# Attention stage: queries on partitions in the value products, with the softmax sums as extra columns

**Profiler page.** How to read it: one execution, slowest core, us unless ns; L and a number is a source line. 1 busy time by engine, 2 the same in 40 slices (tenths; PEclk the granted TensorE clock), 3 DMA queues, 4 the chain that set the end, 5 groups by cost and what they waited for, 6 DMA issues and landing times. The chain is left out here.

```text
span 1845.1 us, 33311 instructions
## 1 busy us (share of the span) xinstructions
PE 1522.8 (83%) x10392; PEld 916.8 (50%) x10392; DVE 1463.3 (79%) x2711; ACT 1173.9 (64%) x1916; POOL 1093.5 (59%) x724
## 2 busy tenths in 40 slices
PE   4998899998888877888888888888888477787866
PEld 2444444444444434555555555555555266665652
DVE  4788888787888756888889888888889378788757
ACT  3556555555556537888788887888888355555534
POOL 3555555555555537878878787787878433333300
PEclk8999989999999996888788887888878698989978
DMA  4555555666555578555565555555555312121002
GB/s 133 158 172 155 171 155 169 177 186 194 181 154 164 153 227 170 137 138 145 139 152 137 136 146 141 149 137 143 144 143 132 111 50 68 45 60 54 2 1 91
DMA packets 275110, 245.50 MB, mean 133 GB/s; under 512 B 22832, under 2 KB 245040, under 8 KB 274992
## 3 DMA queue, kind: packets, MB, share of 16 engines
q1 hardware_dynamic: 274992, 244.05, 48.3%
HBM read 159.56 MB, written 84.41 MB: 132 GB/s over the span
## 5 line engine op out<-in xcount | busy, mean ns | idle before, releaser
L991 POOL TENSOR_TENSOR s_z<-s_a,s_dtb 128x1024 f32<-128x1024 f32 x256 | 596.3, 2364 | 8.4 <-DMA s_dtb<-dt 8.4
L1016 PE MATMUL s_U<-s_dtx,s_bd 32*128 32x256 f32 x2048 | 334.1, 449 | 103.5 <-DVE s_h L1182 71.4
L328 POOL TENSOR_TENSOR m_hid<-m_hb,m_cb 128x512 f32<-128x512 f32 x128 | 201.6, 1575 | 277.9 <-DVE m_hb L681 277.9
L1167 DVE TENSOR_TENSOR s_a<-s_h,s_dA 128x512 f32<-128x512 f32 x512 | 326.8, 679 | 34.0 <-ACT s_dA L1106 33.2
L1016 PEld LDWEIGHTS s_U<-s_dtx,s_bd 32*128 32x128 f32 x2048 | 198.9, 207 | 209.9 <-DVE s_h L1182 121.3
L1106 ACT ACTIVATE s_dA<-s_z 128x512 f32<-128x512 f32 x512 | 286.3, 592 | 11.9 <-DVE s_a L1167 6.1
L1182 DVE TENSOR_TENSOR s_h<-s_a,s_U 128x512 f32<-128x512 f32 x460 | 293.3, 677 | 0.0
L1098 ACT ACTIVATE s_z<-s_z 128x1024 f32<-128x1024 f32 x256 | 267.0, 1043 | 5.2 <-POOL s_z L991 5.2
L550 ACT ACTIVATE m_sl<-m_gu 128x512 f32<-128x512 f32 x144 | 85.7, 595 | 226.0 <-PE m_gu L386 225.7
L1060 PE MATMUL s_Y<-s_h,s_cd 128*32 128x256 f32 x2048 | 187.0, 529 | 0.2 <-DVE s_h L1182 0.2
L385 PE MATMUL m_gu<-m_xnT,m_gate_w 128*128 128x512 f32 x288 | 160.2, 640 | 0.0
(11 more groups left out here) (180 smaller groups left out, 2728.5 us busy)
## 6 DMA issues: line engine op xcount, KB each, us to landing
m_cb<-cs SPq DMA_DIRECT2D x64, 512.0 KB, 8.4
bcd<-m_bcd SPq DMA_DIRECT2D x32, 1024.0 KB, 12.0
s_dtb<-dt SPq DMA_DIRECT2D x256, 128.0 KB, 2.9
s_dtx<-dtx SPq DMA_DIRECT2D x128, 128.0 KB, 3.0
s_bd<-bcd SPq DMA_DIRECT2D x128, 128.0 KB, 3.1
s_cd<-bcd SPq DMA_DIRECT2D x256, 64.0 KB, 2.9
G<-m_G SPq DMA_DIRECT2D x16, 512.0 KB, 3.0
xc<-m_xc SPq DMA_DIRECT2D x16, 512.0 KB, 11.7
```

What stands on the lines that cost most here:

```text
L328: pool.tensor_tensor(hid[:, s], hb[:, s], cb[:, p, j], ALU.mult).then_inc(hid_ok.sem, 1)
L991: pool.tensor_tensor(z[:, t % ZR].rearrange("p (n d) -> p n d", n=4), a16[:], dtb[:, j % RING, t % 4].unsqueeze(1).broadcast_to([P, 4, DI] ...
L1016: mm = pe.matmul(U[:, t % 2, n // 2, n % 2 * DI:(n % 2 + 1) * DI], bd[r, s, q, n % 2 * P:(n % 2 + 1) * P], dtx[r, s, q], start=True, stop= ...
L1167: v.tensor_tensor(a[:, at], h[:, (t - 1) % HR, at], dA[:, at], ALU.mult).then_inc(v_ok.sem, 1)
```

**Old kernel.**

- median of 3 runs: 1850.32 us (1845.96 to 1851.58)
- profiled execution, its own time: 1846.92 us, span 1845.1 us
- VectorE busy, whole span: 1463.3 us, 79%
- TensorE busy, whole span: 1522.8 us, 83%
- granted TensorE clock, mean: 0.874 of full speed (2.4 GHz)
- attention stage: about from 1457 us to the end
- start of the value products, one body to the next: 1593.08, 1611.35, 1629.73, 1647.91, 1668.03 us
- value products of a half, first half of the next body: 2.02 us in most bodies, 3.75 or 3.76 us in five, 2.48 and 2.53 us in two
- the four sum products of a half (L1443): 0.64 us
- the 32 context products of a half (L1448): 0.74 us
- reciprocal (L1603): 57.8 us in 33 instructions

**Computes.**

```python
def _mha_residual(x, Wq, Wk, Wv, Wo, num_heads):
    q = (x @ Wq).reshape(*lead, S, num_heads, hd)
    k = (x @ Wk).reshape(*lead, S, num_heads, hd)
    v = (x @ Wv).reshape(*lead, S, num_heads, hd)
    scores = jnp.einsum('...qhe,...khe->...hqk', q, k) * scale
    attn = jax.nn.softmax(scores, axis=-1)
    ctx = jnp.einsum('...hqk,...khe->...qhe', attn, v)
    return x + ctx.reshape(*lead, S, D) @ Wo

chunks = _mha_residual(xn.reshape(B, nC, CHUNK, D), Wq_l, Wk_l, Wv_l, Wo_l, 16)
summaries = chunks.mean(axis=2)
global_ctx = _mha_residual(summaries, Wq_g, Wk_g, Wv_g, Wo_g, 16)
s = (chunks + global_ctx[:, :, None, :]).reshape(B, S, D)
g = silu(ternary_linear(xn))
x = x + s * g
```

**Change tried.** The operands of the context products change places: the turned exponentials are the stationary operand and the values the moving one, so that queries lie on partitions. The values' tile gets four more columns per product (`CW` = 36), which hold `vmask` and are written once at the start; each product so gives 32 context columns and 4 sums, one for each head j. The products with `osum`, and `osum` with its load, go. The reciprocal is taken of 8 x 4 = 32 columns, the multiplication reads it broadcast over 8 columns, and a transpose of 32 x 32 blocks over 256 columns, with a semaphore wait ahead of it, turns the result into `ctxT`.

```diff
+    CW = CH + 4
-        osum = sb("osum", [P, CH])
-        vb = sb("vb", [P, 2, HC * G, CH])
+        vb = sb("vb", [P, 2, HC * G, CW])
-        rden = sb("rden", [P, HT])
+        rden = sb("rden", [P, HC, 4])
+        ctx_q = sb("ctx_q", [P, HT])
-        C = ps("C", [P, 2, HT])
+        C = ps("C", [P, HC, CW])
+        nm_ok = cnt("nm_ok", 2)
-                 (vmask[:], "vmask"), (osum[:], "osum"), (bmask[:], "bmask")]
+                 (vmask[:], "vmask"), (bmask[:], "bmask")]
@@ contexts (TensorE)
-                for g in range(G):
-                    a = slice(32 * g, 32 * g + 32)
-                    pe.matmul(C[a, 1].rearrange("p (c q) -> p c q", q=CH), osum[:], eT[:, hf, :, g], start=True,
-                              stop=True)
                 for c in range(HC):
                     for g in range(G):
                         a = slice(32 * g, 32 * g + 32)
-                        mm = pe.matmul(C[a, 0, c * CH:(c + 1) * CH], vb[:, hf, c * G + g], eT[:, hf, c, g],
-                                       start=True, stop=True)
+                        mm = pe.matmul(C[a, c], eT[:, hf, c, g], vb[:, hf, c * G + g], start=True, stop=True)
@@ start of the stage (ScalarE)
+            act.activation(vb[:, :, :, CH:].rearrange("p h c j -> p (h c) j"),
+                           vmask[:].unsqueeze(1).broadcast_to([P, 2 * HC * G, 4]), ACT.Copy)
@@ normalise (VectorE)
-                v.reciprocal(rden[:], C[:, 1]).then_inc(rd_ok.sem, 1)
+                v.reciprocal(rden[:], C[:, :, CH:]).then_inc(rd_ok.sem, 1)
                 v.wait_ge(rd_ok.sem, rd_ok.at(k, hf + 1))
-                v.tensor_tensor(ctxT[:, hf], C[:, 0], rden[:], ALU.mult).then_inc(ctx_ok.sem, 1)
+                v.tensor_tensor(ctx_q[:].rearrange("p (c j e) -> p c j e", j=4, e=8),
+                                C[:, :, 0:CH].rearrange("p c (j e) -> p c j e", e=8),
+                                rden[:].unsqueeze(3).broadcast_to([P, HC, 4, 8]), ALU.mult).then_inc(nm_ok.sem, 1)
+                v.wait_ge(nm_ok.sem, nm_ok.at(k, hf + 1))
+                v.transpose(ctxT[:, hf], ctx_q[:]).then_inc(ctx_ok.sem, 1)
```

More of the change, by code:

```diff
@@ L1740, in constants @@
             "vmask": (row[:, None] // 32 == head).astype(np.float32),
-            "osum": (row[:, None] // 32 == np.arange(32) // 8).astype(np.float32),
             "bmask": bmask.astype(np.float32),
```

**Estimate beforehand.** The prediction took a loop through VectorE, ScalarE and TensorE to set each attention body, with VectorE waiting before the maxima. It set 17 us lost to TensorE's clock against 9 us gained: 1858 us, range 1839 to 1871.

**Effect.** The kernel now needs 0.93% more time.

The changed kernel takes 1866.81 us (median of 5 runs, 1861.36 to 1868.36), where the kernel before took 1850.04 us beside it (1844.44 to 1851.58): a ratio of 1.0093, 95% interval 1.0072 to 1.0115. It is 16.8 us slower. The profiled execution has a span of 1861.8 us, 16.7 us more than before.

What follows compares the result with a forecast made beforehand.

Steps and rivals of the forecast that it cites:

- The reciprocals lie beside the loop: Attention bodies, VectorE: both reciprocals are off the loop that sets a body, so some 2.1 us saved mostly becomes waiting.
- the new turn: VectorE, each half: the added transpose, a quarter of the 1.23 us one, was to cost about 0.35 us.
- the small reciprocal: VectorE, each half: the reciprocal of an eighth of the columns was to cost about 0.3 us instead of 1.75 us.
- The two gains: Last body with global half, about 4 us, and shorter normalising of x, 5 us: 9 us gained in all.
- The last body and the global half: End of the stage, where reciprocals do lie on the chain: about 4 us gained.
- The other gain: Normalising x on VectorE: GpSimd's sums come 2 us earlier, 1.77 us goes towards 1.10 us, 0.4 us a body, 5 us.
- The clock: TensorE ahead of the value products: falls in some twelve bodies, not six of fourteen; 2.4 us each, 17 us with later falls.
- later falls: TensorE's clock in the bodies: falls come later and reach further into the scores, 3 us lost.

**Why the direction of the prediction was right and its size wrong.**

**The main cause.** The change takes four products with the 0/1 matrix out of each half, 0.64 us of TensorE's work. Those of one half stood in the stretch ahead of the next body's value products, in which TensorE has little to do while ScalarE copies queries and keys. Without them the granted clock falls from 2.4 to 1.2 GHz in every body, and the value and score products behind that stretch, which are on the loop that sets a body, take 3.76 and about 2.9 us instead of 2.02 and 1.95 us. Putting only four such products per half back, unused, took the changed kernel from 1866.8 to 1837.1 us; filling the gap ahead of the value products with 1.98 us of unused products took it to 1831.1 us, with a granted clock of 0.97 over 260 us of the stage where the changed kernel has 0.85. The products of both halves were put back together, so it isn't shown that those in the thin stretch alone decide.

**The reciprocals lie beside the loop.** So the prediction had it, and for the bodies of the changed kernel it held. The loop runs over the maxima, differences, normalising x, the turn, the exponentials, the copies of queries and keys, the values and the scores. VectorE lost about 1 us per half, and its wait for the scores went from 1.50 us to 6.34 us in a body. An unused reciprocal of 0.94 us per half, added to the changed kernel, moved it from 1866.8 to 1869.4 us only. But lying beside the loop is not the same as being without effect on it. With the four products of each half in place, the same added reciprocal moved the kernel from 1837.1 to 1848.0 us, so there VectorE's sooner end is worth some 11 us between the medians. The prediction put the new turn at 0.35 us and the small reciprocal at 0.3 us; they took 0.45 and 0.35 us.

**The two gains.** Both are there, and both were put a little high. The last body and the global half were put at 4 us and gave 3.4 us (80.9 us from the last value products on, before 84.3 us); with the unused reciprocal in the changed kernel that stretch took 84.2 us again, so this gain is VectorE's. The other gain was a shorter normalising of x, because GpSimd's sums end sooner, put at 0.4 us a body and 5 us in all (0.4 us in fourteen bodies are 5.6 us). In nine of fourteen bodies before, the four operations of the normalising ran into GpSimd's last sum; they took 1.15 to 2.06 us and ended 0.85 or 0.86 us behind that sum each time. In the other five they took 1.10 or 1.11 us, and in every body of the changed kernel 1.11 or 1.12 us. The longest of before, with the value products of its body and the sum that it ran into:

```profile
1686.31 2.48 PE L1428 MATMUL a_V<-a_w,a_x 128*128 128x128 f32 x16 [0.48 <-issue]
...
1693.96 1.27 POOL L1389 TENSOR_TENSOR a_x<-a_x_in,a_so_in 128x512 f32 x1 [0.28 <-POOL a_so_in L1386]
1694.02 2.06 DVE L1631 TENSOR_SCALAR a_xn<-a_x,a_mv,a_rstd 128x128 f32 x4
```

Over fourteen bodies the normalising fell from 19.3 to 15.5 us, 3.7 us in all or 0.27 us a body. It goes into a body one for one: with the four products back alone, bodies at full clock and with a normalising of 1.11 us take 17.64 and 18.02 us in turn (in the longer ones 3.8 us instead of 3.4 us lie between the starts of the maxima and of the normalising), and 17.52 us at the end. The eight bodies before whose value products took 2.02 us are these times plus what their normalising took beyond 1.11 us, within 0.1 us (17.86 us with a normalising of 1.34 us, 18.27 us with 1.76 us). The Trainium skill, page "SBUF — State Buffer", sections "SBUF: two separate sides" and "Who interferes with whom", says that VectorE and GpSimd share one pair of ports as an exclusive lock, which `tensor_scalar` can need. The trace agrees: in those nine bodies the normalising ended when GpSimd's sum had ended, plus 0.85 or 0.86 us.

**The clock, the step that failed in size.** The prediction had the clock fall in 12 of 14 bodies instead of 6, at 2.4 us each and 3 us for later falls, so 17 us lost and 9 us gained, 8 us slower in all (1858 us). The fourteen bodies would take 248.6 us without any fall and with a normalising of 1.11 us: seven of 17.64 us, five of 18.02 us and two of 17.52 us. The changed kernel takes 283.5 us for them, so the clock costs it 34.9 us. The kernel before takes 263.5 us, 14.9 us more than 248.6 us, of which 3.7 us are the longer normalising and 11.2 us the clock. So the clock costs 24 us more, not 17 us, by two errors of about 3 us each:

- What the kernel before already lost was put too high, at 6 x 2.4 = 14 us instead of 11 us. Only four of the six falls were full, with value products of 3.75 or 3.76 us; they cost their bodies 2.2 to 2.5 us. In the other two the value products took 2.53 and 2.48 us and the scores stayed at 1.95 us; these cost 0.9 and 1.0 us, and the prediction took them for full ones.
- It fell in all fourteen of these bodies, not in twelve, if in the first two only for part of the value products (3.38 and 2.91 us). With 2.5 us a body that is 34.9 us, where twelve falls and the 3 us come to 32 us.

That falls would come later and reach further into the scores held: these take 2.72 to 3.17 us behind value products of 3.75 or 3.76 us, before 2.50 to 2.76 us. In all the clock cost 23.7 us, and 3.7 and 3.4 us of gains stand against it, which leaves 16.6 us of the 16.7 us between the two profiled executions. These terms are shares of one measured difference, so that they add up is no test of them. The normalising's share is tested by the eight bodies at full clock, and the clock's share is what is left. The range, 1839 to 1871 us, held the 1866.8 us; the forecast difference, 8 us, was less than half of the measured one.

**The clock's two levels.** The stretches under value products of 3.76 us stand at a granted clock of 0.50, those under products of 2.02 us at 1.00, as here in the kernel before, under value products that began at 1611.35 us (the granted clock is the third number from the end):

```profile
1611.00:1613.00 2.00, 1.65 (x15) 1.68 (x16) 1.97 (x6) 0.25 (x1) 0.00 (x0) 1.00 0.00 0
```

The Trainium skill, page "TensorE: Matmul & The Clock Gate", Part 1 ("What's actually happening"), has it that the clock knows only two states, 1.2 and 2.4 GHz, with nothing between; by that rule the 3.76 and 2.02 us are the two states of the same sixteen instructions, and the trace agrees.

**What to carry to other kernels.**

Work on TensorE that looks like waste can be what holds its clock. Before taking products out of a thin stretch, look at the granted clock behind that stretch: if some repetitions already fall to 0.50 there, fewer products can make it more, and the price is paid by the dense products that follow. The gain of such a change is had by taking it together with filler: here the new form with 1.98 us of unused products per body took 1831.1 us, 0.9% less than before, where the new form alone took 0.9% more. And before shortening an instruction of the engine that looks fullest, see whether that engine waits somewhere in every repetition: VectorE's wait of 1.50 us said that the loop ran elsewhere. Its sooner end can still be worth something through what it releases: here 11 us between the medians once the sum products were in place, next to nothing while the clock fell in every body.

**What was not expected of the hardware.**

- A gap of TensorE isn't in itself what brings the clock down. With the sum products in place and a gap of 2.17 us ahead of the value products, they ran at full clock in 8 of 14 bodies; without the sum products and a gap of only 1.79 us, in none of 15.
- 0.6 us of products per half moved the number of bodies with a fall from 6 of 14 to all of 15. Nothing between these was run, so how the step between them looks stays open.
- A reciprocal of 256 columns took 1.75 us and one of 32 columns 0.35 us on VectorE, 6.3 ns a column (1.403 us by 224), while a multiplication of 256 columns took 0.42 us. A turn of 256 columns took 0.45 us, more than a quarter of the 1.24 us of 1024 columns.
